# Attention kernel: six early output projections, moved from every step of the last unit to other places

## Chip, cores and metric

The kernel runs on one core of one Trainium2 chip. The metric is the device time of one execution in microseconds (us). Three executions of the kernel before took 863.08, 865.19 and 865.67 us; the median is 865.19.

## What is computed

The input x is 4 sequences of 1024 rows of 128. It is normalised row by row; to it are added a 16-head attention of the normalised rows (head size 8, a bias by distance, no mask) and a mixture of experts of them. What matters here is the end of the attention:

```python
scores = jnp.einsum('bhtd,bhsd->bhts', q, k) * scale + bias[None]
w = jax.nn.softmax(scores, axis=-1)
y = jnp.einsum('bhts,bhsd->bhtd', w, v)
y = y.transpose(0, 2, 1, 3).reshape(B, T, C)
return y @ W_proj + b_proj
```

The last line is the output projection: the heads of a row (128 values) times W_proj.

## The kernel before, in words

**Phase 1** (to about 160 us) normalises, makes q, k and v and runs the experts; it stays as it is. Its sum of x, the experts and the biases lies in `acc`.

**Phase 2** (`phase2`, from L991 on) is the attention. Its work is cut into 32 units (`UNITS`), one for each sequence and pair of heads, numbered 0 to 31, and each unit into 8 steps (`NT`), one for each tile of 128 keys. The order on each engine is written out by hand, and the engines meet by semaphores. In step i of a unit:

- TensorE makes two groups of scores (`scores`, L1154), each into a pair of PSUM banks: 0 and 1, or 2 and 3, in turn. A group waits until the exponential of two groups ago has read its pair (`wait_pair`).
- ScalarE takes the exponential of each group (L1287), GpSimd multiplies the diagonal block by a factor (L1118).
- TensorE adds the weighted sums of the tile two steps back (`weigh`, L1182, 16 matmuls) into bank 7. So behind the loop over the units two tiles are left to be weighed.
- For the units ahead TensorE makes all scores once more by keys (L405) into banks 4 to 6, and VectorE takes their maxima (L442). Unit 30 has such work only in steps 0 to 3, unit 31 has none. In step 6 the maxima of the next unit are turned on TensorE (L483), copied by ScalarE (L492) and brought by SP's queue into `q_stage` (L452); the first scores of the next unit wait for that transfer.

Each third unit the sums of three units (one `RING`) are copied (`y_cols`, L1264), turned (`turn_y`, L1193), copied (`y_turned`, L1268), and divided by the row sums (`invert_sums`, L1302; `norm_y`, L1086) into `heads_out`.

**The output** goes by 8 chunks of 4 row tiles (`CHUNKS`, `CT`), two for each sequence. For chunk c:

- `turn_heads(c)` (L1205): 4 transposes of `heads_out` on TensorE into bank `TURN_BANK[c]`;
- a copy of that bank to `turned[:, c % 2]`, on VectorE (`copy_turned`, L1310), for chunk 6 on ScalarE (L1296);
- `project(c)` (L1218): 4 multiplications with W_proj, 8 matmuls in the trace, into bank `OUT_BANK[c]`;
- `add_projection(c)` on VectorE (L1316), which adds the bank to `acc`, and then the store of 256 KB from SP's queue (L1103).

Chunks 0 to 5 (`EARLY` = 6) need only units that are long done. Before, they are turned in steps 0 to 5 of unit 31 and projected in steps 1 to 6, each behind the second group of scores of its step, projection first. All use bank 4 for the turn and bank 5 for the projection, so each turn waits for the copy of the turn before it, and each projection for the addition before it. Behind the loop come the two tiles left to weigh, `turn_y` for the last group, then turns 6 and 7 and projections 6 and 7, which need the last group's heads.

Of the kernel before, what the change touches and what calls it, by code (L numbers as in the profile page):

```python
# [43 lines left out]
UNITS = B * PAIRS  # L44
# [42 lines left out]
def wait(eng, sem, value):  # L87

    if isinstance(value, int) and value <= 0:
        return  # L90
    eng.wait_ge(sem, value)
# [230 lines left out]
def number(t, v):  # L322
    return t * RING + v
# [667 lines left out]
def phase2(nc, sem, psum, values, heads_out, ident, ident_b, k_stage, q_stage, v_stage, factor,  # L991
           acc, wp, out, steps):

    with ExitStack() as ph:
# [18 lines left out]
        turn_copied = sem("heads_t_copied")  # L1013
        last_copied = sem("last_heads_t_copied")
        out_ready = sem("projection_in_psum")
        out_added = sem("projection_added")
        stored = sem("output_stored")
        EARLY = CHUNKS - NT // CT

        TURN_BANK = [4] * (EARLY + 1) + [0]  # L1020
        OUT_BANK = [5] * (EARLY + 1) + [1]
        TILE_STEPS = 2 * NT
        FIRST = len(FIRST_HALVES)
        RING_BANKS = (6, 4, 5)
# [9 lines left out]
        def final(t, v):  # L1034
            return isinstance(t, int) and v == UNITS - 1

        def begins(v):
            return v % RING == 0
# [53 lines left out]
        with nc.Block() as block:  # L1092
# [35 lines left out]
            def _(pe):  # L1128
# [60 lines left out]
                def turn_y(g, bank):  # L1189

                    pe.wait_ge(y_copied, g + 1)
                    for q in range(CT):
                        ins = nc.tensor.transpose(psum[:, bank, q * P:(q + 1) * P], y_cols[:, q * P:(q + 1) * P],  # L1193
                                                  ident[:, :])
                    ins.then_inc(yt_ready, 1)

                def turn_heads(c):

                    batch = c * CT // NT
                    pe.wait_ge(y_done, 2 * ((PAIRS * (batch + 1) - 1) // RING + 1))  # L1200
                    wait(pe, turn_copied, min(c, EARLY))
                    if c == 0:
                        pe.wait_ge(half_used, ring_count(0, UNITS - 2, 1, 0))
                    for n in range(CT):
                        ins = nc.tensor.transpose(psum[:, TURN_BANK[c], n * P:(n + 1) * P],  # L1205
                                                  heads_out[:, c * CT % NT + n, batch * C:(batch + 1) * C],
                                                  ident[:, :])
                    ins.then_inc(turn_ready, 1)

                def project(c):  # L1210

                    if c == CHUNKS - 1:
                        pe.wait_ge(last_copied, 1)
                    else:
                        pe.wait_ge(turn_copied, c + 1)
                    wait(pe, out_added, min(c, EARLY))
                    for n in range(CT):
                        ins = nc.tensor.matmul(psum[:, OUT_BANK[c], n * P:(n + 1) * P],  # L1218
                                               turned[:, c % 2, n * P:(n + 1) * P], wp[:, :], start=True, stop=True)
                    ins.then_inc(out_ready, 1)  # L1220

                def body(t, v):
                    start = isinstance(t, int) and v == 0
                    for i in range(NT):
                        scores(t, v, i, 0)
                        if i >= LAG:
                            weigh(t, v, i - LAG, 0)
                        elif not start:
                            weigh(t, v - 1, NT + i - LAG, 0)
                        ring_halves(t, v, i, 0)  # L1230
                        ring_halves(t, v, i, 1)
                        if i == Y_STEP and begins(v) and v:
                            wait_pair(t, v, ("y", 0, 0))
                            turn_y(earlier(t, v), pair_of(v, ("y", 0, 0)))
                        if i == MAX_STEP and not beyond(t, v + 1):
                            wait_pair(t, v, ("m", 0, 0))
                            steps.turn_maxima(pe, t, v + 1, pair_of(v, ("m", 0, 0)))
                        if i >= LAG:
                            weigh(t, v, i - LAG, 1)
                        elif not start:  # L1240
                            weigh(t, v - 1, NT + i - LAG, 1)
                        scores(t, v, i, 1)
                        ring_halves(t, v, i, 2)
                        ring_halves(t, v, i, 3)
                        if final(t, v):
                            if 1 <= i <= EARLY:
                                project(i - 1)
                            if i < EARLY:
                                turn_heads(i)
                units(body, pe)  # L1250
                for i in range(NT - LAG, NT):
                    weigh(0, UNITS - 1, i, 0)
                    weigh(0, UNITS - 1, i, 1)
                turn_y(LAST_GROUP, LAST_BANK)
                turn_heads(EARLY)
                turn_heads(EARLY + 1)
                project(EARLY)
# [2 lines left out]
            @block.scalar  # L1260
            def _(act):
                def copy_y(g, end):
                    act.wait_ge(pv_done, end * NT)
                    nc.scalar.activation(y_cols[:, :], y_ps, ACT.Copy).then_inc(y_copied, 1)  # L1264

                def copy_yt(g, bank):
                    act.wait_ge(yt_ready, g + 1)
                    nc.scalar.activation(  # L1268
                        y_turned[:, :, :, :],
                        psum[:, bank].rearrange("p (q g w) -> p g q w", q=CT, w=VP)[:, :, :, 0:RING * YW],  # L1270
                        ACT.Copy).then_inc(yt_copied, 1)

                def body(t, v):
                    u = number(t, v)
                    for i in range(NT):
                        for c in range(2):
                            if c == 1 and i == LAG - 1 and begins(v) and v:
                                copy_y(earlier(t, v), u)
                            if c == 1 and i == Y_STEP and begins(v) and v:
                                copy_yt(earlier(t, v), pair_of(v, ("y", 0, 0)))  # L1280
                            if c == 1 and i == MAX_STEP and not beyond(t, v + 1):
                                steps.copy_maxima(act, t, v + 1, pair_of(v, ("m", 0, 0)))
                            n = 2 * i + c
                            bank = pair_of(v, ("s", i, c))
                            act.wait_ge(s_ready, u * TILE_STEPS + n + 1)
                            wait(act, pv_done, u * NT + i + 1 - PROBS // 2)
                            nc.scalar.activation(  # L1287
                                probs[:, n % PROBS], psum[:, bank:bank + 2, :], ACT.Exp).then_inc(e_ready, 1)
                        if i == CT and begins(v - 1) and v > 1:
                            act.wait_ge(y_done, 2 * (earlier(t, v) + 1))  # L1290
                units(body, act)
                copy_y(LAST_GROUP, UNITS)
                copy_yt(LAST_GROUP, LAST_BANK)

                act.wait_ge(turn_ready, EARLY + 1)
                nc.scalar.activation(turned[:, EARLY % 2], psum[:, TURN_BANK[EARLY]], ACT.Copy).then_inc(turn_copied, 1)  # L1296

            @block.vector
            def _(dve):
# [25 lines left out]
                def body(t, v):  # L1325
                    for i in range(NT):
                        if target(t, v, i // CT):
                            ring_halves(t, v, i)
                        if i == CT - 1 and not beyond(t, v + 1):
                            dve.wait_ge(half_used, ring_count(t, v, 1, 0))  # L1330
                            steps.join_halves(dve, t, v + 1)
                        if i == 5 and begins(v) and v:
                            invert_sums(earlier(t, v))
                        if i == CT and begins(v - 1) and v > 1:
                            dve.wait_ge(y_done, 2 * (earlier(t, v) + 1))
                        if final(t, v):
                            if 1 <= i <= EARLY:
                                add_projection(i - 1)
                            if i < EARLY:
                                copy_turned(i)  # L1340
                units(body, dve)
                invert_sums(LAST_GROUP)
                norm_y(dve, nc.vector.tensor_tensor, LAST_GROUP, UNITS - LAST_GROUP * RING)
                copy_turned(EARLY + 1)
                add_projection(EARLY)
                add_projection(EARLY + 1)
# [98 lines left out]
```

## Time and profile before

| | |
|---|---|
| median of three executions | 865.19 us |
| the profiled execution | 863.13 us |
| its span in the trace | 861.3 us |
| mean granted clock of TensorE in it | 0.988 |
| TensorE matmul busy | 817.9 us, 95% of the span, 8492 matmuls |
| VectorE busy | 754.4 us, 88% |
| ScalarE busy | 615.9 us, 71% |
| GpSimd busy | 329.0 us, 38% |

The span runs from the first to the last event of the trace; the execution's time has 1.83 us more around it. Matmuls are pipelined, and the ends of them are modelled: where two follow each other, the distance of their starts says what one costs. Times in the rows are us from the span's start. Unit 31 runs from 824.69 us to the end of the last weighted sum at about 850.3 us.

### The profile page before, as it was taken

To read this page: it belongs to the slowest core of one execution; us is meant where nothing else is said; L and a number is where in the kernel's file an instruction comes from. 1 tells how busy PE (TensorE), PEld (TensorE's weight loads), DVE (VectorE), ACT (ScalarE), POOL (GpSimd) and SP (SyncE) were. 2 spreads that over 40 slices of the span, in tenths; PEclk is the share of its full clock that TensorE was granted. 3 is DMA by queue.
4 is the path that set the end of the run, shared out by engine and by line. 5 is a ranking of instruction groups with operands and counts; after the bars stand their busy time and mean duration, and the time that the engine had idled before them with its cause. 6 is when DMAs were issued, how large, how long until landed. Compare 5 with 4: busy or idle time off the path is not lost.

```text
span 861.3 us, 24617 instructions
## 1 busy us (share of the span) xinstructions
PE 817.9 (95%) x8492; PEld 364.9 (42%) x8492; DVE 754.4 (88%) x1444; ACT 615.9 (71%) x808; POOL 329.0 (38%) x550
## 2 busy tenths in 40 slices
PE   3769999897999999999999999999999999999996
PEld 2345565444344434434444344334344343444454
DVE  5986666874999999999999999999999999999922
ACT  3655555233788888878878887887887887877873
POOL 2435565233333433434334334334333333333331
PEclk9989999998999999999999999999999999999999
DMA  5262332201211111111121111111111111111012
GB/s 173 86 182 63 96 93 73 74 1 31 50 41 41 42 41 41 41 40 40 44 55 51 45 39 39 39 39 39 39 39 40 45 51 56 43 39 40 2 39 62
DMA packets 42037, 46.02 MB, mean 53 GB/s; under 512 B 7516, under 2 KB 30812, under 8 KB 41992
## 3 DMA queue, kind: packets, MB, share of 16 engines
q1 hardware_dynamic: 41992, 45.43, 18.6%
q8 instruction: 27, 0.44, 0.2%
q14 instruction: 18, 0.15, 0.1%
HBM read 30.33 MB, written 14.68 MB: 52 GB/s over the span
## 4 chain that ended last, share of the span: by engine, by line
PE 73%; issue 1%; ACT 1%; DVE 1%; DMA 0%; POOLq 0%; POOL 0%; SPq 0%; ACTq 0%
PE psum L1182 33%; PE psum L405 20%; PE psum L1154 17%; PE psum L1218 1%; PE psum L1193 1%; PE psum L483 1%; PE psum L1205 1%; ACT probs L1287 0%; DVE negmax L442 0%; DMA q_stage<-m_rows 0%; POOLq L1092 0%; POOL probs L1118 0%; SPq L452 0%; DVE acc L1316 0%; ACT y_cols L1264 0%
## 5 line engine op out<-in xcount | busy, mean ns | idle before, releaser
L442 DVE TENSOR_REDUCE negmax<-psum 128x1 f32<-128x512 f32 x976 | 589.8, 682 | 7.6 <-PE psum L405 7.6
L1287 ACT ACTIVATE probs<-psum 128x1024 f32<-128x1024 f32 x512 | 497.5, 1022 | 131.0 <-PE psum L1154 131.0
L1118 POOL TENSOR_TENSOR probs<-probs,factor 128x256 f32<-128x256 f32 x256 | 187.0, 730 | 393.7 <-ACT probs L1287 393.6
L1182 PE MATMUL psum<-probs,v_stage 128*32 128x256 f32 x4096 | 325.4, 392 | 1.3 <-POOL probs L1118 0.9
L405 PE MATMUL psum<-k_stage,q_stage 63*128 63x128 bf16 (+7 forms) x1792 | 249.4, 290 | 4.3 <-DVE negmax L427 2.6
L1154 PE MATMUL psum<-q_stage,k_stage 63*128 63x128 bf16 (+7 forms) x1792 | 218.5, 288 | 4.3 <-PEq L590 1.7
L405 PEld LDWEIGHTS psum<-k_stage,q_stage 63*128 63x128 bf16 (+1 forms) x1792 | 111.7, 94 | 161.1 <-issue 86.6
L1182 PEld LDWEIGHTS psum<-probs,v_stage 128*32 128x32 f32 x4096 | 82.0, 108 | 117.8 <-issue 109.7
L1154 PEld LDWEIGHTS psum<-q_stage,k_stage 63*128 63x128 bf16 (+1 forms) x1792 | 81.1, 94 | 115.9 <-ACT probs L1287 88.5
L627 POOL TENSOR_TENSOR hid<-relu 128x512 f32<-128x512 f32 x32 | 41.4, 1310 | 76.0 <-ACT relu L805 75.5
L801 ACT ACTIVATE relu<-psum,bcol 128x512 f32<-128x512 f32 x32 | 21.7, 685 | 55.1 <-PE psum L707 55.1
L843 DVE TENSOR_TENSOR values<-psum,brow 128x128 f32<-128x128 f32 x32 | 9.1, 284 | 31.8 <-PE psum L677 31.7
L427 DVE TENSOR_REDUCE negmax<-psum 128x1 f32<-128x512 f32 x48 | 30.9, 686 | 6.7 <-PE psum L405 5.7
L705 PE MATMUL psum<-xnT,wi 128*128 128x512 f32 x64 | 33.4, 604 | 2.7 <-ACT maskedT L794 2.7
L714 PE MATMUL psum<-maskedT,wb 128*128 128x512 f32 x64 | 33.6, 625 | 1.5 <-ACT relu L801 1.5
L730 PE MATMUL psum<-wo,hid 128*128 128x128 f32 x256 | 34.2, 296 | 0.1
L730 PEld LDWEIGHTS psum<-wo,hid 128*128 128x128 f32 x256 | 33.6, 212 | 1.3 <-issue 0.7
L805 ACT ACTIVATE relu<-psum,bcol 128x512 f32<-128x512 f32 x32 | 22.0, 688 | 16.7 <-PE psum L714 16.7
L707 PE MATMUL psum<-maskedT,wb 128*128 128x512 f32 x64 | 33.4, 604 | 0.0
L677 PE MATMUL psum<-wx,xnT 128*128 128x264 f32 x64 | 17.4, 412 | 7.2 <-DVE xa L851 7.2
L607 POOL TENSOR_TENSOR acc<-acc,extra 128x512 f32<-128x512 f32 x8 | 12.2, 1521 | 16.5 <-ACT extra L782 16.4
L677 PEld LDWEIGHTS psum<-wx,xnT 128*128 128x128 f32 x64 | 12.0, 199 | 14.9 <-DVE xa L851 9.4
(96 smaller groups left out, 454.7 us busy)
## 6 DMA issues: line engine op xcount, KB each, us to landing
k_stage<-k_parts SPq DMA_DIRECT2D x64, 192.0 KB
q_parts<-parts SPq DMA_DIRECT2D x48, 128.0 KB, 2.3
k_parts<-parts SPq DMA_DIRECT2D x48, 128.0 KB, 2.3
q_stage<-q_parts SPq DMA_DIRECT2D x64, 96.0 KB
factor<-in_factors SPq DMA_DIRECT2D x32, 128.0 KB, 2.5
k_stage<-in_k_rows SPq DMA_DIRECT2D x64, 48.0 KB
out<-acc SPq DMA_DIRECT2D x8, 256.0 KB, 2.3
q_stage<-in_const_rows SPq DMA_DIRECT2D x64, 6.0 KB
```

The source lines that it names most:

```text
L405: ins = nc.tensor.matmul(psum[:, bank, s0 - h * 512:s1 - h * 512], q_stage[a * HB:a * HB + rows, slot, j * P:(j + 1) * P], k_stage[a * HB: ...
L427: nc.vector.tensor_reduce(negmax[:, v, j, a, h:h + 1], psum[:, HALF_BANKS[n % 2], :], AX_X, ALU.max, negate=True).then_inc(half_used, 1)
L442: nc.vector.tensor_reduce(negmax[:, slot_of(v), j, a, h:h + 1], psum[:, bank, :], AX_X, ALU.max, negate=True).then_inc(half_used, 1)
L627: nc.gpsimd.tensor_tensor(hid[:, f], relu[:, f % 2, 0], relu[:, f % 2, 1], ALU.add).then_inc(hid_ready, 1)
L705: nc.tensor.matmul(psum[:, 6 + f % 2, :], wi[:, fs], xnT[:, par], start=True, stop=False)
L707: nc.tensor.matmul(psum[:, 6 + f % 2, :], wb[:, fs], maskedT[:, 0], start=False, stop=True).then_inc(in_ready, 1)
L714: nc.tensor.matmul(psum[:, 6 + f % 2, :], wb[:, fs], maskedT[:, 1], start=False, stop=True, skip_group_check=True).then_inc(in_ready, 1)
L730: last = nc.tensor.matmul(psum[:, Y_BANK, n * P:(n + 1) * P], hid[:, f, n * P:(n + 1) * P], wo[:, f], start=(f == 0), stop=(f == NF - 1))
L1118: nc.gpsimd.tensor_tensor(tile, tile, factor[:, slot], ALU.mult).then_inc(d_ready, 1)
L1154: ins = nc.tensor.matmul(psum[:, bank + a, t0 - c * 512:t1 - c * 512], k_stage[a * HB:a * HB + rows, slot, form, i * P:(i + 1) * P], q_sta ...
L1182: ins = nc.tensor.matmul(y_ps[g:g + VP, cols], v_stage[:, slot, i, a, :], probs[:, (2 * i + c) % PROBS, a, cols], start=(i == 0 and begins ...
L1287: nc.scalar.activation(probs[:, n % PROBS], psum[:, bank:bank + 2, :], ACT.Exp).then_inc(e_ready, 1)
```

## The change

Four of the six early chunks stay in the loop, but at other steps: turn 0 in step 5 of unit 30 and its projection in step 7 of unit 30; turn 1 and projection 1 in steps 0 and 2 of unit 31, turn 2 and projection 2 in steps 3 and 5, turn 3 and projection 3 in steps 6 and 7. Chunks 4 and 5 go behind the loop: their turns behind the last weighted sum and ahead of `turn_y`, their projections behind `turn_y` and ahead of turns 6 and 7. Turn 4 goes to bank 2, turn 5 to bank 3, projection 5 to bank 1; these belonged to the scores. On VectorE copies 4 and 5 stand ahead of the last reciprocal, additions 4 and 5 behind the last `norm_y`. The counts that turns and projections wait for are written out as tables to suit. The number of instructions of each kind is the same.

```diff
-        TURN_BANK = [4] * (EARLY + 1) + [0]
-        OUT_BANK = [5] * (EARLY + 1) + [1]
+        TURN_BANK = (4, 4, 4, 4, 2, 3, 4, 0)
+        OUT_BANK = (5, 5, 5, 5, 5, 1, 5, 1)
+        TURN_AFTER = (0, 1, 2, 3, 0, 0, 4, 0)
+        OUT_AFTER = (0, 1, 2, 3, 4, 0, 5, 6)
+        TURN_AT = {(UNITS - 2, 5): 0, (UNITS - 1, 0): 1, (UNITS - 1, 3): 2, (UNITS - 1, 6): 3}
+        PROJECT_AT = {(UNITS - 2, 7): 0, (UNITS - 1, 2): 1, (UNITS - 1, 5): 2, (UNITS - 1, 7): 3}
+        LAST_TURNS = range(len(TURN_AT), EARLY)
...
-                    wait(pe, turn_copied, min(c, EARLY))
+                    wait(pe, turn_copied, TURN_AFTER[c])
...
-                    wait(pe, out_added, min(c, EARLY))
+                    wait(pe, out_added, OUT_AFTER[c])
...
-                        if final(t, v):
-                            if 1 <= i <= EARLY:
-                                project(i - 1)
-                            if i < EARLY:
-                                turn_heads(i)
+                        if (v, i) in PROJECT_AT:
+                            project(PROJECT_AT[v, i])
+                        if (v, i) in TURN_AT:
+                            turn_heads(TURN_AT[v, i])
                 units(body, pe)
                 for i in range(NT - LAG, NT):
                     weigh(0, UNITS - 1, i, 0)
                     weigh(0, UNITS - 1, i, 1)
+                for c in LAST_TURNS:
+                    turn_heads(c)
                 turn_y(LAST_GROUP, LAST_BANK)
+                for c in LAST_TURNS:
+                    project(c)
                 turn_heads(EARLY)
                 turn_heads(EARLY + 1)
                 project(EARLY)
...
                 act.wait_ge(turn_ready, EARLY + 1)
+                act.wait_ge(out_ready, EARLY - 1)
                 nc.scalar.activation(turned[:, EARLY % 2], psum[:, TURN_BANK[EARLY]], ACT.Copy).then_inc(turn_copied, 1)
...
-                        if final(t, v):
-                            if 1 <= i <= EARLY:
-                                add_projection(i - 1)
-                            if i < EARLY:
-                                copy_turned(i)
+                        if (v, i) in PROJECT_AT:
+                            add_projection(PROJECT_AT[v, i])
+                        if (v, i) in TURN_AT:
+                            copy_turned(TURN_AT[v, i])
                 units(body, dve)
+                for c in LAST_TURNS:
+                    copy_turned(c)
                 invert_sums(LAST_GROUP)
                 norm_y(dve, nc.vector.tensor_tensor, LAST_GROUP, UNITS - LAST_GROUP * RING)
+                for c in LAST_TURNS:
+                    add_projection(c)
                 copy_turned(EARLY + 1)
```

## Rows read from the trace of the kernel before

**Rows 1.** Busy time by stretches: stretch, length, engines' busy time (instructions), clock, DMA share, GB/s

```profile
core 0: us, PE busy (x) PEld busy (x) DVE busy (x) ACT busy (x) POOL busy (x), PEclk, DMA share, GB/s
820.00:825.00 5.00, 3.88 (x51) 1.37 (x51) 0.00 (x0) 4.49 (x6) 3.29 (x8) 1.00 0.03 6
...
835.00:840.00 5.00, 5.00 (x52) 3.42 (x56) 1.93 (x4) 3.08 (x3) 1.41 (x2) 1.00 0.28 83
```

**Rows 2.** Chain that ended last, in order of time: start us, us, what

```profile
812.31 0.59 PE psum L1193 x4
...
828.64 1.09 PE psum L1218 x8
829.73 0.44 PE psum L1205 x4
830.17 0.33 PE psum L1154 x6
830.50 1.00 PE psum L1182 x16
```

**Rows 3.** Timeline of unit 30's end: start, us, engine, line, operation [idle before <-releaser]

```profile
819.42 0.92 PE L1154 MATMUL psum<-q_stage,k_stage 51*128 51x128 bf16 x8
...
820.78 1.02 ACT L1287 ACTIVATE probs<-psum 128x1024 f32<-128x1024 f32 x1
...
821.30 0.22 PE L483 MATMUL psum<-ident_b,m_pad 128*128 128x128 bf16 x1 [0.39 <-POOL m_pad L477]
...
822.46 3.77 ACT L1287 ACTIVATE probs<-psum 128x1024 f32<-128x1024 f32 x4 [0.51 <-PE psum L1154]
...
823.57 0.39 PE L1154 MATMUL psum<-q_stage,k_stage 51*128 51x384 bf16 x4
...
824.69 0.39 PE L1154 MATMUL psum<-q_stage,k_stage 63*128 63x128 bf16 x4 [0.73 <-DMA q_stage<-m_rows]
```

**Rows 4.** Timeline of unit 31: a turn and its copy, a projection and its addition

```profile
826.34 0.66 PE L1205 MATMUL psum<-ident,heads_out 128*128 128x128 f32 x4
...
827.03 0.69 DVE L1310 COPY turned<-psum 128x512 f32<-128x512 f32 x1 [8.69 <-PE psum L1205]
...
828.57 1.16 PE L1218 MATMUL psum<-wp,turned 128*128 128x128 f32 x8
...
829.77 0.69 DVE L1316 TENSOR_TENSOR acc<-psum,acc 128x512 f32<-128x512 f32 x1 [2.05 <-PE psum L1218]
```

**Rows 5.** Timeline of the end: last scores to last addition

```profile
846.86 0.39 PE L1154 MATMUL psum<-q_stage,k_stage 51*128 51x384 bf16 x4
...
847.30 1.02 ACT L1287 ACTIVATE probs<-psum 128x1024 f32<-128x1024 f32 x1 [0.30 <-PE psum L1154]
...
849.17 1.07 PE L1182 MATMUL psum<-probs,v_stage 128*32 128x256 f32 x16 [0.92 <-POOL probs L1118]
850.31 0.60 ACT L1264 ACTIVATE y_cols<-psum 128x512 f32<-128x512 f32 x1 [1.99 <-PE psum L1182]
...
850.96 0.66 PE L1193 MATMUL psum<-ident,y_cols 128*128 128x128 f32 x4 [0.72 <-ACT y_cols L1264]
851.65 0.53 ACT L1268 ACTIVATE y_turned<-psum 128x432 f32<-128x432 f32 x1 [0.75 <-PE psum L1193]
852.22 0.45 DVE L1302 RECIPROCAL y_inv<-y_turned 128x48 f32<-128x48 f32 x1 [5.88 <-ACT y_turned L1268]
...
853.26 1.56 PE L1205 MATMUL psum<-ident,heads_out 128*128 128x128 f32 x8 [1.64 <-DVE heads_out L1086]
854.00 0.60 ACT L1296 ACTIVATE turned<-psum 128x512 f32<-128x512 f32 x1 [1.81 <-PE psum L1205]
...
857.91 0.69 DVE L1316 TENSOR_TENSOR acc<-psum,acc 128x512 f32<-128x512 f32 x1 [0.46 <-PE psum L1218]
```

**Rows 6.** Busy time and granted clock of two stretches behind the last weighted sum

```profile
850.20:853.20 3.00, 0.70 (x8) 0.42 (x4) 0.95 (x3) 1.13 (x2) 0.00 (x0) 1.00 0.00 0
...
853.20:857.20 4.00, 3.94 (x20) 3.71 (x21) 1.13 (x2) 0.60 (x1) 0.00 (x0) 0.57 0.00 0
```

**Rows 7.** DMA issues of the page: size, us from issue to landing

```profile
out<-acc SPq DMA_DIRECT2D x8, 256.0 KB, 2.3
```

## The prediction

> **What bounds the kernel now.** The busy shares of the page are averages over stages with different limits, so the first view I used was the busy time by stretches near the end, where all the changed work lies. In 820 to 825 us, the end of unit 30, TensorE works 3.88 of 5.00 us and ScalarE 4.49; in 835 to 840, inside unit 31, it is the other way: TensorE 5.00, ScalarE 3.08, VectorE 1.93 [rows 1]. So unit 30's end has room on TensorE, and unit 31 has none.
>
> The chain of waits says what fills it. Behind a step's second scores come projection 1.09 and turn 0.44, then the next step's scores 0.33 and its weighted sums 1.00 [rows 2]. From the first scores of unit 31 at 824.69 to its first turn at 826.34 are 1.65 [rows 3, 4], a step without output work; (1.65 - 1.00)/2 = 0.325 is one group of scores. A full step is 1.65 + 1.09 + 0.44 = 3.18 us, all on TensorE, 1.53 of it output work. ScalarE would need two exponentials a step; four in a row take 3.77 us with 1.02 for one, so their pitch is (3.77 - 1.02)/3 = 0.92 us and a step costs it 1.85 [rows 3]. Without output work a step would be ScalarE's (1.85 against 1.65), with it a step is TensorE's (3.18). The change takes three of the six pairs of turn and projection out of unit 31.
>
> **The change part by part.** Call S a group of scores (0.325), W the weighted sums of one tile (1.00), T a turn (0.44), P a projection (1.09) [rows 2].
>
> *Unit 30, turn 0 behind step 5.* The scores of step 5 begin at 819.42 and take 0.325; T then lasts to 820.19. The next exponential, of step 6, starts at 820.78 [rows 3], and an exponential starts 0.44 after its scores (846.86 to 847.30 [rows 5]), so scores at 820.19 serve it up to 820.34. The transpose of the maxima at 821.30 waits for GpSimd [rows 3]; in front of it come the scores and half a W, to 821.02. Cost: 0, covered by ScalarE's queue of exponentials; if that were gone, 0.44. VectorE copies for 0.69 [rows 4] at about 820.4; from 820 to 825 it has nothing to do [rows 1].
>
> *Unit 30, projection 0 behind step 7.* The scores of that step begin at 823.57, so P runs 823.90 to 824.99. The first scores of unit 31 wait for the transfer of the maxima and begin at 824.69 [rows 3]. So 0.79 of the 1.09 falls into a wait that is there anyway, and 0.30 is added. Bounds: 0.30 if the transfer keeps its time, 1.53 if all of T and P were paid. I take 0.30, since the slack is in the rows.
>
> *Unit 31.* Before, from 824.69 to the end of the issue of the last W at 850.17 (849.17 + 1.00 [rows 5]): 8 steps of 1.65 = 13.20, 2 W behind the loop = 2.00, six T + P = 9.18, and a wait of 0.98 before the last W, which stands for GpSimd's product: scores at 846.86, 0.325 of them, one W, so 848.19 to 849.17 [rows 5]. Sum 25.36; measured 25.48, so 0.12 is in small gaps and is kept. After, from 824.99: 13.20 + 2.00 + three T + P = 4.59 + 0.12 = 19.91, and the end is 844.90. The wait goes too: projection 3 now stands behind the last scores. These begin at 841.48, their exponential at 841.92; from an exponential's start to the W that needs it are 1.87 us (847.30 to 849.17), which gives 843.79, and TensorE comes to that W at 843.90. P covers the wait with 0.1 us to spare. ScalarE: 16 exponentials from 825.43 at 0.92 could be at the last one by 839.3, earlier than TensorE's 841.92, so TensorE still sets the pace; steps 1 and 4, which carry nothing, may each pay up to 0.20 (1.85 - 1.65), but what TensorE did ahead of them is late enough that I find at most 0.02 of it. Gain of this part: 850.17 - 844.90 = 5.27.
>
> *Behind the last weighted sum.* Let L be the end of its issue. Before: copy of y from L + 0.14, its turn at L + 0.79, copy on ScalarE at L + 1.48, reciprocal at L + 2.05, turn 6 at L + 3.09, last addition at L + 7.74 [rows 5]. Now turns 4 and 5 stand first, in banks 2 and 3, which the scores have left: L to L + 0.88, so the turn of y starts 0.09 late, and everything to the normalised heads with it (L + 3.18). What queues behind: VectorE copies turn 4 from 0.70 after its start (826.34 to 827.03 [rows 4]), to L + 1.39, and turn 5 to L + 2.09, 0.05 ahead of the reciprocal, now due at L + 2.14. TensorE ends the turn of y at L + 1.47 (0.59 for one [rows 2]), then P4 and P5 to L + 3.65. So turn 6 starts at L + 3.65 instead of L + 3.09: 0.56 late. VectorE adds 4 and 5 from L + 3.14 to L + 4.53 (0.69 each [rows 5]) and is free when turn 7 lands at L + 4.78.
>
> *The clock there.* In 850.2 to 853.2 TensorE works 0.70 us of 3.00 at a granted clock of 1.00 (2.4 GHz); in the next 4.00 us the mean is 0.57, so most of it at 0.50 (1.2 GHz) [rows 6]. So a nearly idle TensorE lost its clock just before T6, T7, P6 and P7, which with their copies take 4.65 us, from 853.26 to 857.91 [rows 5]. At the full clock: T 0.70 to ScalarE's copy, 0.60 [rows 5] + 0.05 for it, two P, of which the last is read 1.20 after its start (828.57 to 829.77 [rows 4]): 0.70 + 0.65 + 1.09 + 1.20 = 3.64. With the change TensorE is at work from L to L + 4.52 almost without a break, so I take the full clock: last addition at L + 3.65 + 3.64 = L + 7.29, against L + 7.74: 0.45 gained.
>
> *Stores.* Eight of 256 KB, 2.3 us each to land [rows 7]. The last two additions stand 1.09 apart as before 1.15; stores 4 and 5 go out 3 us earlier. From the end of the last addition (858.60) to the end of the span are 2.70, kept. Store 0 begins behind the maxima's transfer in SP's queue, which has landed by then. Semaphore waits: the new constants ask for copies and additions that lie over 1 us back; cost 0.
>
> Sum: 5.27 + 0.45 = 5.7 us. The profiled execution, 863.13 (span 861.3 and 1.83 around it), would become 857.4. The three runs shown are 863.08, 865.19 and 865.67; the profiled one is at their low end, 2.06 under the median. On the median the forecast is 865.19 - 5.7 = 859.5.
>
> **Rivals.**
> *A: the clock falls behind the loop all the same.* For it: of L to L + 1.47 all is transposes, and the rows cannot say how much work holds the clock; the 0.70 us of work before the fall were mostly transposes too [rows 5, 6]. Against: P4 and P5, 2.18 us of matmuls, now stand in the gap. Price: T6 to the last addition takes 4.65 instead of 3.64, 1.0 us: 860.5; with P5 slow as well up to 1.7: 861.2. The Trainium skill, page "TensorE: Matmul & The Clock Gate", section "Part 4: PE-mode transpose", says that transposes do not count as busy for the clock in the way matmuls do. By that rule the added turns help nothing and this rival gains weight; the rows of before agree so far as the turn of y did not hold the clock. I give it 0.17.
> *B: unit 30 has no room.* T0 makes the exponential of step 6 and the transpose of the maxima late, and the transfer moves with them; then up to 1.53 is paid where I count 0.30: 860.7. For it: ScalarE is the tight engine there. Against: the slack worked out above. 0.09.
> *C: ScalarE paces unit 31.* If an exponential came every 1.35 us in place of 0.92, because its scores always stand behind a P, the last would start at 825.43 + 15 x 1.35 = 845.7, 3.8 us later: gain 1.9, 863.3. It swallows the gain from a pitch of 1.29 on. Against: in unit 30 four come at 0.92 [rows 3]. 0.04.
> *D: slower.* With bare steps in which it waits for ScalarE, TensorE could lose its clock inside unit 31. The T and P there and behind come to twice their length, the attention too. With 18 of the last 24 us at 1.2 GHz, 9 us more would be paid: 868.5. It decides from about 16.6 us on (half of it, 8.3, is 5.7 + 2.6). Against: 3.88 busy of 5.00 held 1.00 in unit 30 [rows 1]. 0.03.
>
> **Numbers.** Forecast 0.67, A 0.17, B 0.09, C 0.04, D 0.03. A difference of 0.3%, 2.6 us, is about what can be told from none. The forecast, A and B are all faster by more: 0.93; C is 0.04 the same; D 0.03. Predicted 859.5. The spread of the runs alone makes 857.4 to 860.0; 0.6 below it if P0 is hidden whole and the gaps shrink with the work: 856.8; above it A and B with the spread: 861.8.
>
> **What would show it.** Right: the last W starts near 843.9; steps of unit 31 last 1.7, 2.1 and 2.7 us; no wait before the last W, or one under 0.2; its first scores near 825.0; the granted clock stays 1.00 to the last projection; turn 6 about 3.6 us behind the last W's end, and the span ends near 855.6. Wrong: idle TensorE between the scores of unit 31 in sum over 1 us (C), first scores after 825.5 (B), a clock of 0.50 in the last 8 us (A) or ahead of them (D), a reciprocal that waits for the copy of turn 5.

## The result, and the profile after

The changed kernel took 857.18 us (median of five executions, 853.49 to 858.56), the kernel before 863.36 in five. The ratio is 0.9915, 95% interval 0.9891 to 0.9939: 7.3 us gained, somewhere from 5.3 to 9.4. A second sample (below) has 0.9928, 0.9911 to 0.9945: 6.2 us, 4.8 to 7.7. The ratio weighs all executions and isn't that of the two medians, which are 6.2 us apart in the first sample and 7.1 in the second. So the kernel is faster by more than can be mistaken for nothing. Both samples lie above the 5.7 us of the forecast, but both intervals hold it. The execution that was profiled is the fastest of the five: 853.49, span 851.7, which is 9.6 us less than the span of before.

The first thing to settle is where the two profiles part. VectorE's join of unit 31's maxima (L437) is the last event ahead of everything that was changed. It started at 817.75 us in the profile before; in the one after (timeline of VectorE: start, us, engine, line, operation):

```profile
812.48 1.88 DVE L442 TENSOR_REDUCE negmax<-psum 128x1 f32<-128x512 f32 x3
814.39 0.22 DVE L437 TENSOR_TENSOR m_min<-negmax 128x16 f32<-128x16 f32 x1
```

So 3.36 of the 9.6 us were there before any changed instruction ran. The rest, 6.24 us, lies behind it. The end of unit 30 and the start of unit 31 (timeline of TensorE), which answer to [rows 3]:

```profile
816.06 0.40 PE L1159 MATMUL psum<-q_stage,k_stage 51*128 51x128 bf16 x6
816.39 0.66 PE L1210 MATMUL psum<-ident,heads_out 128*128 128x128 f32 x4
816.98 0.39 PE L1159 MATMUL psum<-q_stage,k_stage 51*128 51x512 bf16 x2
...
817.94 0.22 PE L483 MATMUL psum<-ident_b,m_pad 128*128 128x128 bf16 x1
...
820.21 0.39 PE L1159 MATMUL psum<-q_stage,k_stage 51*128 51x384 bf16 x4
820.53 1.16 PE L1223 MATMUL psum<-wp,turned 128*128 128x128 f32 x8
821.62 0.39 PE L1159 MATMUL psum<-q_stage,k_stage 63*128 63x128 bf16 x4
821.94 1.07 PE L1187 MATMUL psum<-probs,v_stage 128*32 128x256 f32 x16
822.95 0.39 PE L1159 MATMUL psum<-q_stage,k_stage 63*128 63x512 bf16 x2
823.27 0.66 PE L1210 MATMUL psum<-ident,heads_out 128*128 128x128 f32 x4
823.85 0.40 PE L1159 MATMUL psum<-q_stage,k_stage 51*128 51x128 bf16 x6
824.18 1.07 PE L1187 MATMUL psum<-probs,v_stage 128*32 128x256 f32 x16
825.18 0.61 PE L1159 MATMUL psum<-q_stage,k_stage 63*128 63x512 bf16 x8
825.73 1.07 PE L1187 MATMUL psum<-probs,v_stage 128*32 128x256 f32 x16
```

None of these rows has a wait in brackets any more; in unit 31 TensorE waited 0.9 us for GpSimd before and for nothing now. The transpose of the maxima (L483) stands 3.55 us behind the join, as it did before (821.30 - 817.75), so turn 0 did not make it late, and it no longer waits. The first scores of unit 31 stand at 821.62, 7.23 us behind the join; before it was 824.69 - 817.75 = 6.94, so turn 0 and projection 0 cost 0.29 there. Unit 31 with its two last weighted sums ends at 841.55, where turn 4 starts (second row below): 19.93 us where it was 25.48. Then the end of the kernel (timeline), against [rows 5]:

```profile
839.63 1.98 PE L1187 MATMUL psum<-probs,v_stage 128*32 128x256 f32 x32
841.55 1.09 PE L1210 MATMUL psum<-ident,heads_out 128*128 128x128 f32 x8
841.68 0.60 ACT L1272 ACTIVATE y_cols<-psum 128x512 f32<-128x512 f32 x1 [2.00 <-PE psum L1187]
842.24 1.29 DVE L1319 COPY turned<-psum 128x512 f32<-128x512 f32 x2 [1.81 <-PE psum L1210]
...
842.48 0.60 PE L1198 MATMUL psum<-ident,y_cols 128*128 128x128 f32 x4
...
842.99 2.05 PE L1223 MATMUL psum<-wp,turned 128*128 128x128 f32 x16
843.11 0.53 ACT L1276 ACTIVATE y_turned<-psum 128x432 f32<-128x432 f32 x1 [0.83 <-PE psum L1198]
843.68 0.45 DVE L1311 RECIPROCAL y_inv<-y_turned 128x48 f32<-128x48 f32 x1
...
844.88 1.04 PE L1210 MATMUL psum<-ident,heads_out 128*128 128x128 f32 x8
845.51 0.60 ACT L1305 ACTIVATE turned<-psum 128x512 f32<-128x512 f32 x1 [1.87 <-PE psum L1210]
...
846.16 2.05 PE L1223 MATMUL psum<-wp,turned 128*128 128x128 f32 x16 [0.25 <-ACT turned L1305]
...
848.25 0.69 DVE L1325 TENSOR_TENSOR acc<-psum,acc 128x512 f32<-128x512 f32 x1 [0.20 <-PE psum L1223]
```

Turns 4 and 5 (8 matmuls at 841.55) and projections 4 and 5 (16 at 842.99) fill what was idle. The last addition starts 6.57 us behind the copy of y, before 857.91 - 850.31 = 7.60. And the clock (busy time by stretches; columns as in [rows 1], the clock is the third number from the right), against [rows 6]:

```profile
841.57:844.57 3.00, 3.00 (x30) 2.85 (x27) 2.15 (x5) 1.13 (x2) 0.00 (x0) 1.00 0.25 70
844.57:848.57 4.00, 3.40 (x29) 2.97 (x27) 2.99 (x6) 0.60 (x1) 0.00 (x0) 1.00 0.45 131
```

In all, from the join to the copy of y 32.56 - 27.29 = 5.27 us are gained, from there to the last addition 1.03, and the way from it to the end of the span is 0.06 longer.

### The profile page after: what moved, and what is told of

Same layout as the page of the kernel before. It is cut to its first block, busy times and chain, and to the rows that moved or that the text cites. A ratio compares the mean times of both kernels' runs of the same rounds, so it can differ in the third digit from the quotient of the medians.

```text
span 851.7 us, 24614 instructions
## 1 busy us (share of the span) xinstructions
PE 816.6 (96%) x8492; PEld 362.7 (43%) x8492; DVE 752.1 (88%) x1444; ACT 615.2 (72%) x808; POOL 329.5 (39%) x550
## 4 chain that ended last, share of the span: by engine, by line
PE 74%; issue 0%; DVE 0%; ACT 0%; ACTq 0%
PE psum L1187 34%; PE psum L405 20%; PE psum L1159 17%; PE psum L1223 1%; PE psum L1198 1%; PE psum L483 1%; PE psum L1210 0%; DVE negmax L442 0%; ACT probs L1295 0%; DVE acc L1325 0%; ACT turned L1305 0%; ACTq L91 0%
## 5 line engine op out<-in xcount | busy, mean ns | idle before, releaser
L705 PE MATMUL psum<-xnT,wi 128*128 128x512 f32 x64 | 35.7, 641 | 2.7 <-ACT maskedT L794 2.7
L714 PE MATMUL psum<-maskedT,wb 128*128 128x512 f32 x64 | 34.7, 640 | 1.5 <-ACT relu L801 1.5
L707 PE MATMUL psum<-maskedT,wb 128*128 128x512 f32 x64 | 34.7, 625 | 0.0
L730 PE MATMUL psum<-wo,hid 128*128 128x128 f32 x256 | 32.2, 285 | 0.1
L730 PEld LDWEIGHTS psum<-wo,hid 128*128 128x128 f32 x256 | 31.5, 201 | 1.1 <-issue 0.7
L714 PEld LDWEIGHTS psum<-maskedT,wb 128*128 128x128 f32 x64 | 10.7, 192 | 18.3 <-ACT relu L801 11.1
L707 PEld LDWEIGHTS psum<-maskedT,wb 128*128 128x128 f32 x64 | 12.2, 199 | 14.3 <-issue 14.1
```

The source lines that it names most:

```text
L705: nc.tensor.matmul(psum[:, 6 + f % 2, :], wi[:, fs], xnT[:, par], start=True, stop=False)
L707: nc.tensor.matmul(psum[:, 6 + f % 2, :], wb[:, fs], maskedT[:, 0], start=False, stop=True).then_inc(in_ready, 1)
L714: nc.tensor.matmul(psum[:, 6 + f % 2, :], wb[:, fs], maskedT[:, 1], start=False, stop=True, skip_group_check=True).then_inc(in_ready, 1)
L730: last = nc.tensor.matmul(psum[:, Y_BANK, n * P:(n + 1) * P], hid[:, f, n * P:(n + 1) * P], wo[:, f], start=(f == 0), stop=(f == NF - 1))
```

## The experiments

All stages below are read in the same way: from the join (L437) to the copy of y (L1264 in the kernel before), "to y"; from there to the start of the last addition, "the tail". The clock is the mean granted clock of 4 us of the tail, laid as the second row of [rows 6]; below 1.00, part of the stretch ran at 1.2 GHz.

| kernel | join at, us | to y | tail | clock in the tail |
|---|---|---|---|---|
| before | 817.75 | 32.56 | 7.60 | 0.57 |
| before, second profile | 817.52 | 32.55 | 7.90 | 0.71 |
| before, third profile | 819.27 | 32.57 | 7.71 | 0.60 |
| after | 814.39 | 27.29 | 6.57 | 1.00 |
| after, second profile | 817.85 | 27.30 | 6.57 | 1.00 |
| nothing behind the loop | 817.90 | 30.57 | 6.37 | 1.00 |
| the same, second profile | 819.06 | 30.56 | 6.38 | 1.00 |
| last pair later | 819.42 | 31.64 | 7.82 | 0.72 |
| the same, second profile | 813.96 | 31.65 | 6.38 | 1.00 |
| idle multiplications | 819.58 | 32.55 | 6.46 | 1.00 |
| idle turns | 816.37 | 32.56 | 6.47 | 1.00 |
| pair 0 in unit 31 | 820.06 | 28.60 | 6.57 | 1.00 |
| grouped | 819.56 | 28.14 | 6.57 | 1.00 |
| three behind | 816.16 | 25.96 | 7.73 | 1.00 |

The stages of one kernel agree within 0.02 us from profile to profile wherever the clock is the same. The join does not: it moves by 6 us. So the time of a single execution says little here. These have one execution each, and only their stages are used: last pair later (864.10 us, the second time 857.21), idle multiplications (864.08), idle turns (860.63), pair 0 in unit 31 (860.50), the second profile of nothing behind the loop (861.23) and the third of before (864.78).

### The kernel before against itself

> The kernel before, unchanged, timed against itself. In the two profiles shown so far 3.4 us of the 9.6 us between the spans lie ahead of unit 30's step 4, where nothing was changed. Theory 1 (executions differ in phase 1, whatever the kernel): the interval holds 1.000 and is some 0.2 to 0.3% wide to either side, and this profile's step 4 of unit 30 stands somewhere between 814 and 819 us. Theory 2 (the changed program itself reaches that point earlier): this profile stands at 817.5 within 0.5 us, as the first one did. Behind unit 30's step 4 nothing differs by either: 24.69 to 850.17 is 25.5 us, last addition 7.7 us behind it.

Ratio 0.9988 (0.9974 to 1.0001), with medians of 863.14 and 864.67, so the same within what can be told; the join at 817.52. By itself that join could not tell the two theories apart, since both took it in.

### The changed kernel once more

> The changed kernel once more. From its first profile: unit 31's first scores to the last weighted sum's end 19.9 us, last addition 6.7 us behind it, first scores 0.29 us later than before. That is 5.26 + 1.04 = 6.3 us that the change explains. Theory 1: ratio 0.9927 within 0.002, and the point of step 4 of unit 30 varies as in the kernel before. Theory 2 (3.4 us more come from the changed program ahead of it): ratio 0.989, and the point stands at 814.2 again.

Ratio 0.9928 (0.9911 to 0.9945), median 857.61. The stages are those of the first profile, the join stands at 817.85 and not at 814.4. Theory 2 falls: the 3.4 us ahead of the join belong to the execution, not to the change.

### Nothing early behind the loop

```diff
-        TURN_AT = {(UNITS - 2, 5): 0, (UNITS - 1, 0): 1, (UNITS - 1, 3): 2, (UNITS - 1, 6): 3}
-        PROJECT_AT = {(UNITS - 2, 7): 0, (UNITS - 1, 2): 1, (UNITS - 1, 5): 2, (UNITS - 1, 7): 3}
+        TURN_AT = {(UNITS - 2, 5): 0, (UNITS - 1, 0): 1, (UNITS - 1, 1): 2, (UNITS - 1, 3): 3, (UNITS - 1, 4): 4,
+                   (UNITS - 1, 6): 5}
+        PROJECT_AT = {(UNITS - 2, 7): 0, (UNITS - 1, 1): 1, (UNITS - 1, 2): 2, (UNITS - 1, 4): 3, (UNITS - 1, 5): 4,
+                      (UNITS - 1, 7): 5}
```

The banks are 4 and 5 for all early chunks again, with the counts to suit.

> The changed kernel, but chunks 4 and 5 are turned and projected in unit 31 as well, so nothing early stands behind the loop. Theory 1: unit 31 takes two turns and two projections more, 2 x (1.09 + 0.44) = 3.06 us, so 23.0; behind the loop TensorE is nearly idle again, the clock falls, and the last addition is 7.7 us behind the last weighted sum as before: in all 4.1 us slower than the changed kernel, 2.2 faster than before (ratio 0.9975). Rival (the clock behind the loop falls or not by chance): the tail is 6.7 us, and the kernel 3.2 faster than before.

Ratio 0.9958 (0.9943 to 0.9974), median 859.97. To y it takes 3.28 us more than the changed kernel (3.06 expected), so two pairs less in unit 31 are worth 3.3 us. The tail went the rival's way: 6.37, the clock held. A second profile:

> The kernel with nothing early behind the loop once more. In its first profile TensorE idled behind the loop as in the kernel before, yet kept its clock: last addition 6.4 us behind the copy of y's start, against 7.6 and 7.9 before. Theory 1a (with that much idle time the clock falls in some executions and in others not): either 6.4 at a clock of 1.00 or 7.5 to 7.9 with a fall. Rival (covering the wait ahead of the last weighted sum is what holds the clock): 6.4 again, but the kernel before with its last pair one step later, which covers it too, had 7.8.

The tail was 6.38, the clock again 1.00, with TensorE as idle as in the kernel before (busy time by stretches):

```profile
849.51:852.51 3.00, 0.70 (x8) 0.42 (x4) 0.94 (x3) 1.13 (x2) 0.00 (x0) 1.00 0.23 70
852.51:856.51 4.00, 3.14 (x24) 2.72 (x24) 1.90 (x3) 0.60 (x1) 0.00 (x0) 1.00 0.00 0
```

### The last pair one step later, and a third profile of before

```diff
-                            if 1 <= i <= EARLY:
+                            if 1 <= i < EARLY:
                                 project(i - 1)
+                            if i == NT - 1:
+                                project(EARLY - 1)
```

and the same for `add_projection`.

> The kernel before, but projection 5 stands behind the last scores instead of one step earlier, so that it covers the wait of 0.98 us for GpSimd's product. Theory 1: unit 31 takes 25.48 - 0.98 = 24.5 us and the tail is unchanged, 7.7. Rival (the wait returns elsewhere, or VectorE's addition 5 behind the loop delays the reciprocal): 25.5 in unit 31, or a tail over 7.9.

> The kernel before with projection 5 behind the last scores, a second profile. Unit 31 0.9 us shorter than before again; the tail 7.5 to 7.9 us with a fall of the clock, or 6.4 without one.

> The kernel before, a third profile. Theory 1a: 7.5 to 7.9 us from the copy of y to the last addition, or 6.4 if the clock does not fall this time. Theory 1 on phase 1: the join of unit 31's maxima stands later the longer TensorE ran at 1.2 GHz in the first 220 us: about 816 at 14 us, 818 at 17, 819.5 at 23.

To y 31.64 and 31.65: 0.92 us less than before. So a projection behind the last scores gives this much by itself (projection 5 here, projection 3 in the changed kernel), since it covers the wait for GpSimd. The tail was 7.82 once, with a fall, and 6.38 once, without one. In the third profile of before the clock fell again:

```profile
851.73:854.73 3.00, 0.70 (x8) 0.42 (x4) 0.94 (x3) 1.13 (x2) 0.00 (x0) 1.00 0.00 0
854.73:858.73 4.00, 3.88 (x20) 3.49 (x21) 1.19 (x2) 0.60 (x1) 0.00 (x0) 0.60 0.00 0
```

With TensorE at work for 0.70 of the 3.00 us, the clock fell in 4 of 7 profiles: in 3 of 3 of the kernel before, in 1 of 2 of last pair later, in none of 2 of nothing behind the loop. A fall costs 1.2 to 1.5 us (7.60 to 7.90 against 6.38). The wait ahead of the last weighted sum does not decide it alone, as the kernel that covers it did both. Whether that wait makes a fall likelier is open: no profile of the kernel before kept its clock, so its own tail at 1.00 was never seen.

### Idle work behind the loop of the kernel before

```diff
+                for bank in (2, 3):
+                    for n in range(CT):
+                        nc.tensor.transpose(psum[:, bank, n * P:(n + 1) * P], ident[:, :], ident[:, :])
                 turn_y(LAST_GROUP, LAST_BANK)
+                for bank in (2, 3):
+                    for n in range(CT):
+                        nc.tensor.matmul(psum[:, bank, n * P:(n + 1) * P], ident[:, :], wp[:, :], start=True, stop=True)
                 turn_heads(EARLY)
```

> The kernel before, with idle work on TensorE behind the loop and nothing else: two turns of the identity ahead of the turn of y, two multiplications of it with W_proj behind it, in banks 2 and 3, read by nobody. Unit 31 stays at 25.5 us. Theory 1 (the tail is shorter after the change since TensorE keeps its clock): turn 6 stands about 3.3 us behind the last weighted sum's end, the granted clock stays 1.00, from turn 6 to the last addition 3.4 us instead of 4.65, last addition 6.7 us behind the last weighted sum instead of 7.74. Rival (the order of the additions shortened it): 4.65 stay, and turn 6 is late by 0.2, so 7.9.

> As the kernel with two turns and two multiplications of idle work behind the loop, but with four turns in place of the two multiplications, so that TensorE is as busy and with transposes alone. Theory 1 (any work of TensorE holds the clock): the same as with multiplications, last addition 6.7 us behind the last weighted sum. Rival (transposes do not count): the clock falls as in the kernel before, 4.65 us from turn 6, last addition 7.9.

Both gave 1.00 throughout, and tails of 6.46 and 6.47. With multiplications, turn 6 to the last addition took 3.43 us (855.16 to 858.59) where it was 4.65, with the additions in the order of before; so the rival, the order of the additions, falls. The one with transposes alone:

```profile
848.82:851.82 3.00, 3.00 (x32) 3.00 (x28) 0.86 (x3) 1.13 (x2) 0.00 (x0) 1.00 0.00 0
851.82:855.82 4.00, 3.29 (x27) 2.73 (x25) 1.90 (x4) 0.60 (x1) 0.00 (x0) 1.00 0.00 0
```

With work in that stretch (these two, and the five profiles of kernels with chunks 4 and 5 there) the clock fell in none of 7. That fits theory 1; if the work made no difference, all four falls of 14 profiles would be among the seven idle ones by luck about once in 29. One profile with transposes alone is no proof that they hold the clock, since without any such work it held in 3 of 7.

### Pair 0 in unit 31

```diff
-        TURN_AT = {(UNITS - 2, 5): 0, (UNITS - 1, 0): 1, (UNITS - 1, 3): 2, (UNITS - 1, 6): 3}
-        PROJECT_AT = {(UNITS - 2, 7): 0, (UNITS - 1, 2): 1, (UNITS - 1, 5): 2, (UNITS - 1, 7): 3}
+        TURN_AT = {(UNITS - 1, 0): 0, (UNITS - 1, 1): 1, (UNITS - 1, 3): 2, (UNITS - 1, 6): 3}
+        PROJECT_AT = {(UNITS - 1, 1): 0, (UNITS - 1, 2): 1, (UNITS - 1, 5): 2, (UNITS - 1, 7): 3}
```

> The changed kernel, but turn 0 and projection 0 stand in steps 0 and 1 of unit 31. Theory 1 (unit 30 hides 1.24 of their 1.53 us): first scores of unit 31 0.3 us earlier against step 4 of unit 30, unit 31 longer by 1.5, in all 1.2 slower than the changed kernel. Rival (unit 31 had room for them beside ScalarE): unit 31 longer by less than 1.0.

The first scores of unit 31 wait for the transfer again, as before (timeline of TensorE):

```profile
825.88 0.39 PE L1159 MATMUL psum<-q_stage,k_stage 51*128 51x384 bf16 x4
826.98 0.39 PE L1159 MATMUL psum<-q_stage,k_stage 63*128 63x128 bf16 x4 [0.70 <-DMA q_stage<-m_rows]
```

They stand 6.92 us behind the join, 0.31 earlier than in the changed kernel; the stage to y is 1.30 us longer in all. So the pair costs 1.61 us in unit 31 and 0.31 in unit 30, about as theory 1 had it (1.5 and 0.3).

### Grouped

```diff
-        TURN_AT = {(UNITS - 2, 5): 0, (UNITS - 1, 0): 1, (UNITS - 1, 3): 2, (UNITS - 1, 6): 3}
+        TURN_AT = {(UNITS - 2, 5): 0, (UNITS - 2, 7): 1, (UNITS - 1, 2): 2, (UNITS - 1, 5): 3}
```

> The changed kernel, but turns 1, 2 and 3 stand right behind projections 0, 1 and 2, in the same step. In the profile after, a turn that follows scores took 0.58 us to the next scores and one that follows a projection in the profile before 0.44. Theory 1 (TensorE paces unit 31 throughout): 0.42 us less, 0.14 of it in unit 30. Rival (ScalarE paces the steps that become bare): the bare steps take 1.87 instead of 1.65 and nothing is gained, or up to 0.4 us is lost. Too little for the times; the profile's stages tell.

Ratio 0.9920 (0.9899 to 0.9940), which can't be told from the changed kernel's; the stage can: 28.14 to y, 0.85 us more. TensorE waits (timeline of TensorE):

```profile
825.70 1.16 PE L1223 MATMUL psum<-wp,turned 128*128 128x128 f32 x8
826.70 0.60 PE L1210 MATMUL psum<-ident,heads_out 128*128 128x128 f32 x4
827.23 0.39 PE L1159 MATMUL psum<-q_stage,k_stage 63*128 63x128 bf16 x4
...
830.10 0.39 PE L1159 MATMUL psum<-q_stage,k_stage 63*128 63x512 bf16 x2
830.98 0.40 PE L1159 MATMUL psum<-q_stage,k_stage 51*128 51x256 bf16 x6 [0.49 <-ACT probs L1295]
...
837.91 0.39 PE L1159 MATMUL psum<-q_stage,k_stage 51*128 51x512 bf16 x2 [0.49 <-ACT probs L1295]
```

Part of the loss, 0.44, is turn 1: it stands in unit 30 now, where projection 0 already filled the wait for the transfer, so the first scores stand 7.67 behind the join instead of 7.23. The rest, 0.41, is in unit 31, though turn 1 (0.58) has gone from it. It has two bare steps in a row twice, and in the second of them the scores find their banks still being read by ScalarE: two waits of 0.49. The last two weighted sums also take 2.20 us instead of 1.92. The rival held, and my 0.42 of gain did not come. So here it is the spreading of turns and projections over different steps that keeps TensorE without a wait.

### Three behind

```diff
-        TURN_BANK = (4, 4, 4, 4, 2, 3, 4, 0)
-        OUT_BANK = (5, 5, 5, 5, 5, 1, 5, 1)
-        TURN_AFTER = (0, 1, 2, 3, 0, 0, 4, 0)
-        OUT_AFTER = (0, 1, 2, 3, 4, 0, 5, 6)
-        TURN_AT = {(UNITS - 2, 5): 0, (UNITS - 1, 0): 1, (UNITS - 1, 3): 2, (UNITS - 1, 6): 3}
-        PROJECT_AT = {(UNITS - 2, 7): 0, (UNITS - 1, 2): 1, (UNITS - 1, 5): 2, (UNITS - 1, 7): 3}
+        TURN_BANK = (4, 4, 4, 4, 2, 3, 4, 2)
+        OUT_BANK = (5, 5, 5, 5, 1, 0, 5, 1)
+        TURN_AFTER = (0, 1, 2, 3, 0, 0, 4, 5)
+        OUT_AFTER = (0, 1, 2, 3, 0, 0, 4, 5)
+        TURN_AT = {(UNITS - 2, 5): 0, (UNITS - 1, 1): 1, (UNITS - 1, 5): 2}
+        PROJECT_AT = {(UNITS - 2, 7): 0, (UNITS - 1, 3): 1, (UNITS - 1, 7): 2}
```

with `turned[:, c % 3]` and the waits for it one projection later.

> The changed kernel with chunk 3 behind the loop too: turns 3, 4, 5 behind the last weighted sum, projections 3, 4, 5 behind the turn of y, a third buffer for the turned heads, and projection 2 behind the last scores of unit 31. Theory 1 (TensorE paces unit 31 and the idle stretch behind it is already full): unit 31 is about 1.5 us shorter, turn 6 about 1.4 us later, the sum within 0.3 us of the changed kernel. Rival (there was room left behind the loop): 1 us faster than it. Second rival (ScalarE paces unit 31 by now): unit 31 is shorter by less than 1.0 and the kernel is slower than the changed one by 0.5 or more.

Ratio 0.9903 (0.9885 to 0.9921), median 855.22. The interval overlaps both of the changed kernel's, so the times do not tell them apart. The stages say 1.33 less to y and 1.16 more in the tail, 0.2 us in all, as theory 1 had it. Its turn 6 now stands behind three turns, the turn of y and three projections (timeline of TensorE):

```profile
841.99 1.53 PE L1210 MATMUL psum<-ident,heads_out 128*128 128x128 f32 x12
843.35 0.60 PE L1198 MATMUL psum<-ident,y_cols 128*128 128x128 f32 x4
843.79 2.84 PE L1223 MATMUL psum<-wp,turned 128*128 128x128 f32 x24
846.47 1.04 PE L1210 MATMUL psum<-ident,heads_out 128*128 128x128 f32 x8
```

### What moves the join

A stretch's time at 1.2 GHz is twice (1 - granted clock) times its length. Summed over stretches of 5 us from 0 to 220 us, beside the join's time:

| profiles | us at 1.2 GHz before 220 us | join at, us |
|---|---|---|
| after; last pair later (second); three behind; idle turns | 13.6, 13.7, 13.7, 13.6 | 814.4, 814.0, 816.2, 816.4 |
| before; nothing behind; after (second) | 17.0, 17.0, 17.1 | 817.8, 817.9, 817.9 |
| before (second) | 20.4 | 817.5 |
| grouped; idle multiplications; last pair later; before (third); nothing behind (second) | 22.9, 22.9, 23.0, 23.2, 23.8 | 819.6, 819.6, 819.4, 819.3, 819.1 |
| pair 0 in unit 31 | 25.8 | 820.1 |

The profiles of one kernel stand in different lines, and different kernels in one line. The third profile of before (23.2 us) came at 819.3, where 819.5 was expected. But the fit is loose: at 13.6 and 13.7 us the join stood anywhere from 814.0 to 816.4, and at 20.4 no later than at 17. In the first 220 us TensorE's clock falls at other times in these two executions. Stretches of the first profile before and of the first after (columns as above):

```profile
25.00:35.00 10.00, 7.25 (x23) 3.37 (x22) 8.38 (x33) 6.85 (x15) 1.93 (x2) 1.00 0.22 64
...
45.00:60.00 15.00, 8.61 (x42) 6.60 (x41) 13.67 (x39) 8.06 (x39) 4.39 (x3) 0.77 0.64 173
160.00:170.00 10.00, 8.18 (x30) 2.56 (x32) 8.50 (x16) 2.27 (x5) 4.55 (x4) 1.00 0.50 144
200.00:210.00 10.00, 6.73 (x34) 6.31 (x33) 1.54 (x4) 1.70 (x6) 5.55 (x11) 0.66 0.02 4
```

```profile
25.00:35.00 10.00, 7.25 (x17) 3.62 (x18) 8.38 (x36) 5.30 (x15) 1.25 (x2) 0.67 0.19 54
...
45.00:60.00 15.00, 11.34 (x54) 7.37 (x53) 14.04 (x46) 11.26 (x45) 6.27 (x4) 1.00 0.64 176
160.00:170.00 10.00, 10.00 (x33) 2.98 (x32) 6.97 (x12) 2.27 (x5) 4.56 (x4) 0.83 0.33 96
200.00:210.00 10.00, 6.28 (x43) 5.85 (x43) 1.29 (x6) 0.87 (x4) 4.56 (x10) 0.83 0.01 3
```

The table is a correlation over 14 profiles; no kernel here sets the clock of the first 220 us, so it isn't shown that the clock alone moves the join.

## Why the prediction was right and wrong

**The mechanism was right in the main.** TensorE paced unit 31, unit 30's end hid most of pair 0, the last projection covered the wait for GpSimd, and the stretch behind the loop took chunks 4 and 5. Term by term:

- *Pair 0 in unit 30*: 0.30 forecast, 0.29 measured. Its absence and presence show the same (pair 0 in unit 31).
- *Unit 31*: 19.91 forecast, 19.93 measured. That it is so close is luck. A turn between scores costs 0.58 (823.27 to 823.85), not the 0.44 that I read behind a projection: 0.42 more for three. Against that, two groups of scores that follow each other take 0.55 (825.18 to 825.73) and not 0.65, twice; the last two weighted sums take 1.92 (839.63 to 841.55) and not 2.00; and the 0.12 kept for small gaps was not there.
- *The wait of 0.98*: its cover, tried by itself, gave 0.92.
- *Behind the last weighted sum*: here a term of the sum was too small. I had the last addition at L + 7.29, 0.45 less than before. It came at L + 6.70 (841.55 to 848.25), 1.04 less than the L + 7.74 of before (1.03 counted from the copy of y). Turn 6 starts 1.89 behind projection 4 (842.99 to 844.88) and not 2 x 1.09 = 2.18, and the last addition 3.37 behind turn 6 (to 848.25) and not 3.64; 0.20 of this is again two projections in a row (846.16 to 848.25, 2.09 and not 2.29). I had used a duration read inside the loop, where a projection stands between scores and a turn, for a place where projections follow each other.
- *Clock*: I expected 1.00, and 1.00 it was; rival A did not come in any of 7 profiles with work there. But I took the fall of before as given. The kernel before had it in 3 of 3 profiles (mean tail 7.74, so a gain of 1.2 us in the tail), but kernels with the same idle stretch had it in 1 of 4. Without it their tail is 6.38, shorter than 6.57: the two chunks behind the loop cost 0.2 us there and save 3.3 in unit 31. Over all seven idle tails (mean 7.17) the tail's gain is 0.6 us, not 1.03. How often the clock of the kernel before falls there is not known from three profiles.

**Two steps failed: the base, and the term behind the last weighted sum.** The base is the larger. "On the median the forecast is 865.19 - 5.7" rests the whole forecast, and its range, on a median of three, though the profiled execution stood 2.06 under it. Later medians of the kernel before were 863.36, 864.67 and 863.02. The changed kernel's median of 857.18 is 2.3 us under the 859.5; 1.8 of them are the base (865.19 against 863.36), 0.5 the gain. The measured ratio of 0.9915, on the base of 863.36, makes 856.0 us, below my low end of 856.8; with that base the forecast would have been 857.7 and its low end 855.0.

The second is the term of 0.45, which measured 1.03 between the first two profiles: 0.56 of the difference is what the row above says of projections and turns priced from the loop. With it the change was forecast at 5.7 us. The stages of the two first profiles say 5.27 + 1.03 - 0.06 = 6.2, with the mean tail of the kernel before 6.4, with the mean of all idle tails 5.8; the runs say 7.3 (5.3 to 9.4) and 6.2 (4.8 to 7.7). That the first sample says 1 us more isn't explained by the change, and its medians do not say it. One of its five executions is at 853.49, and in that one the join stood 3.4 us earlier than in the profile before.

Rivals B (0.09) and D (0.03) fell with the first profile: no wait in unit 30's last steps or in unit 31, clock 1.00. Rival C was wrong for this change, but it is close by: in the grouped kernel ScalarE makes TensorE wait 0.49 us in two bare steps. Its sum had a slip: a pitch of 1.29 puts the last exponential 2.9 us late (825.43 + 15 x 1.29 against 841.92), which takes half of the gain of 5.7 and not all; all of it would take 1.48.

## What to carry to other kernels

When moved work has to be priced, take its duration from a place with the same neighbours: the same projection took 1.09 us between scores (820.53 to 821.62) and about 0.94 beside its like, and a projection and its turn together 1.53 when one follows the other, 1.09 + 0.58 = 1.67 when each stands between scores. Compare two profiles from the last event that the change can't touch; here 3.4 of 9.6 us lay ahead of it. And where two engines come near each other, try to spread the extra work so that no two steps in a row stand bare: the same work in pairs took 0.85 us longer than spread out, 0.41 of it in the steps themselves.

## What the hardware showed that I had not expected

With the same work of TensorE behind the loop, 0.70 us in 3.00, TensorE's clock fell to 1.2 GHz in 4 of 7 profiles and stayed at 2.4 GHz in 3, in one kernel (last pair later) both ways. What decides it was not found. And the start of the kernel differs from execution to execution: the time at 1.2 GHz ahead of 220 us ranged from 13.6 to 25.8 us, and the join of unit 31's maxima from 814.0 to 820.1. The Trainium skill, page "TensorE: Matmul & The Clock Gate", section "Part 4: PE-mode transpose", says that transposes don't count as busy in the way matmuls do. In the kernel with transposes alone behind the loop the clock stayed at 1.00, but in one profile; whether they hold it is open.
